# Larger strain groups without a token's own bond, a displacement in two steps, and small loads on ScalarE's queue

**Profile.** The page is one execution under the profiler, slowest core; times in us unless marked ns, Lnnn a source line. Parts: engine busy times, 40 slices in busy tenths (PEclk is TensorE's granted clock), DMA queues, the critical chain, the costliest instruction groups (busy, mean ns, idle before and its releaser), DMA issues.

```text
span 825.4 us, 12727 instructions; the slowest of 8 cores (809.1 to 825.4 us)
## 1 busy us (share of the span) xinstructions
PE 523.3 (63%) x4105; PEld 262.6 (32%) x4105; DVE 630.6 (76%) x835; ACT 660.2 (80%) x699; POOL 138.2 (17%) x129
## 2 busy tenths in 40 slices
PE   0746426264785851574497758671587778896986
PEld 0422213021333320131143523330254353452653
DVE  4484533997979588878898988869998899775561
ACT  0497974999899999998879999989999999640321
POOL 3152020021010101220002024101200222111022
PEclk9978867565887975686689879875789899898999
DMA  9759883076220011976102029584304543739111
GB/s 186 120 93 172 203 154 88 0 150 132 64 52 1 26 52 19 175 144 133 41 14 64 27 58 211 106 151 102 65 23 69 115 114 62 155 57 179 43 52 51
DMA packets 148948, 76.84 MB, mean 93 GB/s; under 512 B 131523, under 2 KB 132947, under 8 KB 148628
## 3 DMA queue, kind: packets, MB, share of 16 engines
q1 hardware_dynamic: 141508, 64.59, 35.9%
q0 software_dynamic: 7376, 11.44, 9.2%
HBM read 44.33 MB, written 19.01 MB: 77 GB/s over the span
## 4 chain that ended last, share of the span: by engine, by line
ACT 25%; PE 23%; DVE 19%; issue 14%; DMA 14%; SPq 3%; POOL 1%; DVEq 1%; ACTq 0%; POOLq 0%
ACT s_ring L921 14%; DVE s_ring L724 9%; ACT s_ring L915 7%; PE ps_q L1126 4%; PE ps_q L1145 4%; DMA s_wb<-Ebuf 4%; PE ps_x L1076 3%; PE ps_q L1032 3%; PE ps_q L1157 3%; DMA s_bd<-BD 2%; DMA Ebuf<-s_w 2%; PE ps_q L1170 2%; DMA s_lnfm<-s_tokT 2%; DVE s_xk L808 2%; SPq L624 2%
## 5 line engine op out<-in xcount | busy, mean ns | idle before, releaser
L724 DVE TENSOR_TENSOR s_ring<-s_D 128x2048 bf16<-128x2048 bf16 x256 | 320.4, 1278 | 31.5 <-PE ps_x L1076 29.6
L921 ACT ACTIVATE s_ring<-s_ring,s_pcols 128x512 bf16<-128x512 bf16 (+1 forms) x384 | 297.4, 857 | 2.8 <-DVE s_ring L724 2.7
L915 ACT ACTIVATE s_ring<-s_ring,s_bdmgc 128x2048 bf16<-128x2048 bf16 x128 | 247.9, 1994 | 17.1 <-DVE s_ring L724 17.0
L1076 PE MATMUL ps_x<-s_ring,s_bd 128*32 128x256 bf16 (+1 forms) x1536 | 98.7, 371 | 191.7 <-ACT s_ring L921 98.8
L1076 PEld LDWEIGHTS ps_x<-s_ring,s_bd 128*32 128x32 bf16 x1536 | 35.4, 103 | 246.2 <-issue 244.3
L553 POOL TENSOR_TENSOR s_rs<-s_ve,s_mhalf 128x1 f32<-128x1 f32 (+2 forms) x34 | 37.5, 1102 | 448.5 <-DVE s_ve L680 448.5
L1126 PE MATMUL ps_q<-s_wcp,s_stage 128*128 128x512 bf16 x256 | 76.0, 455 | 15.9 <-DVE s_stage L782 15.9
L1145 PE MATMUL ps_q<-s_xk,s_wk 128*128 128x256 bf16 x512 | 70.9, 303 | 9.3 <-DVE s_xk L808 9.3
L1032 PE MATMUL ps_q<-s_wval,s_lnfm 128*128 128x512 bf16 x224 | 65.1, 448 | 12.9 <-DMA s_lnfm<-s_tokT 12.9
L541 POOL TENSOR_TENSOR s_x<-s_th,s_x 128x512 f32<-128x512 f32 x32 | 45.1, 1411 | 140.8 <-DVE s_th L826 140.7
L1170 PE MATMUL ps_q<-s_wv,s_kact 128*128 128x512 bf16 x256 | 65.7, 407 | 4.0 <-ACT s_kact L954 4.0
(11 more groups left out here) (104 smaller groups left out, 603.6 us busy)
## 6 DMA issues: line engine op xcount, KB each, us to landing
s_x<-xs SPq DMA_DIRECT2D x19, 512.0 KB, 5.7
out<-s_x SPq DMA_DIRECT2D x16, 512.0 KB, 3.2
s_xt<-xs SPq DMA_DIRECT2D x13, 512.0 KB, 4.9
VALbuf<-s_stage SPq DMA_DIRECT2D x16, 256.0 KB, 4.0
s_v<-VALbuf SPq DMA_DIRECT2D x16, 256.0 KB, 4.7
Ebuf<-s_w SPq DMA_DIRECT2D x16, 256.0 KB, 4.0
s_wval<-W_val POOLq DMA_DIRECT2D x8, 256.0 KB, 8.7
s_wcp<-W_cproj POOLq DMA_DIRECT2D x8, 256.0 KB, 7.3
```

Source lines behind the costliest of these rows:

```text
L724: e.tensor_tensor(AP(s_ring[:, :].tensor, ring(G), [[NR * 2048, 128], [2 * w, n], [w, 2], [1, w]]), AP(d, 2 * pi * DW + 1 + j0, [[row, 128 ...
L915: e.activation(out=at, in_=at, func=AF.Gelu, bias=s_bdmgc[:, 0:1]).then_inc(a_act, 1)
L921: k = e.activation(out=at, in_=at, func=AF.Gelu, bias=s_pcols[:, j:j + 1])
L1076: i = e.matmul(ps_x[32 * cg:32 * cg + 32, w * ht:w * ht + w], s_bd32[:, pi * 128 + v * 32:pi * 128 + v * 32 + 32], s_ring[:, at + ht * w:a ...
```

**Timings so far.**

| what | us |
|---|---|
| time, median of 3 runs (lowest to highest) | 825.61 (822.59 to 834.8) |
| the profiled execution's own time; span of its slowest core | 826.89; 825.4 |
| ScalarE (ACT) busy | 660.2 (80%) |
| VectorE (DVE) busy | 630.6 (76%) |
| TensorE (PE) busy; its weight loads (PEld) | 523.3 (63%); 262.6 (32%) |
| VectorE's subtractions into the ring (L724), 256 | 320.4, idle before them 31.5 |
| chain that ended last: ScalarE, TensorE, VectorE, issue, DMA | 25%, 23%, 19%, 14%, 14% |

**Task.**

```
x = x + attn(layernorm(x));  x = x + ffn(layernorm(x))     # x: 2 x 8192 x 1024, f32
attn, 16 heads, each token t over the window j of its 64 last tokens, itself among them:
  disp = x @ W_disp (16 per head), val = x @ W_val (64 per head)
  strain[t, j] = disp[t - 63 + j] - disp[t]
  bond   = gelu(strain @ W_strain + rel_emb[j] @ W_pos) @ W_bond
  damage = sigmoid(gelu(strain @ W_dmg + b_dmg) @ W_dmg_out + b_dmg_out)
  weights = softmax_j(bond - 10 * damage), masked ahead of the sequence
  out = (weights @ val windows) @ W_cproj
ffn: xr, xk = mixes of x and the token before; r = sigmoid(xr @ W_r.T)
  out = r * (relu(xk @ W_k.T) ** 2 @ W_v.T)
```

**Change tried.**

- A group is 4096 columns instead of 2048, the ring has three groups instead of six, and one reduction on TensorE follows each group. In chunks of four tiles a group is one row of window positions, in chunks of two tiles two rows, each with its own subtraction.
- The last window position is the token itself, whose strain is zero. Its subtraction and gelu are left out; its gelu is computed once on a single column (`own`) and read repeatedly by the reduction.
- Displacement is computed in two steps: `disp` (x times `W_disp`), evicted to `s_disp`, then `dsd` (times the block-diagonal weights). The products `wdt` and `wds` of the weights go.
- Identity, `W_disp` and the small weights are loaded in f32 on ScalarE's DMA queue and cast by ScalarE; the loads on SyncE's queue are in a new order.
- There are two staging buffers, and a second buffer `s_lnq` for the normed tiles 4 and 5. The value product's copies to staging are on VectorE for the tiles up to 9.
- The estimates of `plan` are set anew, and it takes steps at most 0.1 us behind the first instead of 0.15 us.

```diff
-BASE = [16 * t for t in FIRST] + [16 * NTILE]
+BASE = [8 * t for t in FIRST] + [8 * NTILE]
-NR = 6
+NR = 3
-AHEAD = 3
+AHEAD = 2
@@ group
-    g, n = divmod(G - BASE[c], 4 * TILES[c])
-    half, q = divmod(n, 2 * TILES[c])
+    g, n = divmod(G - BASE[c], 2 * TILES[c])
+    half, q = divmod(n, TILES[c])
+def rows(G):
+    c, _, _, q = group(G)
+    k = 4 // TILES[c]
+    return range(k * q, k * q + k)
+def partner(G):
+    c, g, _, q = group(G)
+    return g == 3 and q == TILES[c] - 1
+def pair_at(t):
+    return "lnq" if FIRST[1] + 2 <= t < FIRST[1] + 4 else "lnfm"
-LANDING = {"trd": 4.5, "yrd": 4.5, "ldx": 5.0, "vst": 3.0, "dump": 3.5, "read": 3.0, "ldv": 3.3, "ldx1": 3.0, "ldx2": 4.5, "out": 3.0}
+LANDING = {"trd": 2.5, "yrd": 2.5, "ldx": 5.0, "vst": 4.0, "dump": 4.2, "read": 6.8, "ldv": 4.7, "ldx1": 3.0, "ldx2": 5.7, "out": 4.0}
@@ plan
-        add(("sub", G), "dve", 1.19, before, (f"ring{G % NR}",))
-        add(("gelu", G), "act", 1.95 if pi else 2.16 if TILES[c] == 4 else 2.3, (("sub", G),), (), (), 0.0, 60.0)
+        add(("sub", G), "dve", 2.4 * part, before, (f"ring{G % NR}",))
+        add(("gelu", G), "act", (3.7 if pi else 4.35 if TILES[c] == 4 else 5.1) * part, (("sub", G),), (), (), 0.0, 60.0)
-                add(("valev", t, h), "act", 0.6, (("val", t, h),), (), (("val", t, h),), 0.0, 11.0)
+                add(("valev", t, h), "dve" if t < FIRST[3] else "act", 0.6, (("val", t, h),), (), (("val", t, h),), 0.0, 11.0)
+                add(("disp", c, hf), "pe", 2.0, tuple(("trd" if by_dma(("lns", u)) else "lnev", u) for u in (t - 1, t)) + begun,
+                    ("Q",), (), 0.0, 10.0)
+                add(("dispev", c, hf), "dve", 0.69, (("disp", c, hf),), ("disp",), (("disp", c, hf),), 0.0, 10.0)
-                    add(("dsd", c, hf, pi), "pe", 2.0, (("val", t, 1),) + ((("sub", BASE[c - 1] - 1), ("xarg",)) if c > 1 else ()), ("Q",),
-                        ("lnfm0", "lnfm1") if pi else (), 0.0, 10.0)
+                    add(("dsd", c, hf, pi), "pe", 0.35, (("dispev", c, hf),), ("Q",),
+                        ("disp",) if pi else (), 0.0, 10.0)
-        at, key, held = min((x for x in can if x[0] < first + 0.15), key=lambda x: (rank(x[1]), x[0]))
+        at, key, held = min((x for x in can if x[0] < first + 0.1), key=lambda x: (rank(x[1]), x[0]))
@@ gpsimd_program
-        e.dma_start(out=s_ident[:, :], in_=dw["IDENT"][:, :]).then_inc(l_small, 16)
-        weights(s_wd, "W_disp", l_disp)
-        e.dma_start(out=s_bdsd[:, :], in_=dw["BDSD"][:, :]).then_inc(l_small, 16)
-        e.dma_start(out=s_bd32[:, :], in_=dw["BD32"][:, :]).then_inc(l_small, 16)
@@ scalar_program, ahead of its list
+        e.dma_start(out=s_identf[:, :], in_=dw["IDENT"][:, :]).then_inc(l_ident, 16)
+        for h in range(2):
+            e.dma_start(out=s_wdf[:, 1024 * h:1024 * h + 1024].rearrange("p (b f) -> p b f", b=4),
+                        in_=AP(dw["W_disp"].tensor, 4 * h * 128 * 256, [[256, 128], [128 * 256, 4], [1, 256]])).then_inc(l_disp[h], 16)
+        e.dma_start(out=s_bdsdf[:, :], in_=dw["BDSD"][:, :]).then_inc(l_small, 16)
+        e.dma_start(out=s_bd32f[:, :], in_=dw["BD32"][:, :]).then_inc(l_small, 16)
@@ vector_program, sub
-                e.tensor_tensor(AP(s_ring[:, :].tensor, ring(G), [[NR * 2048, 128], [2 * w, n], [w, 2], [1, w]]),
...
+                for v in rows(G):
+                    n = 3 if v == 3 and partner(G) else 4
+                    k = e.tensor_tensor(AP(s_ring[:, :].tensor, ring(G) + 8 * w * (v - rows(G)[0]), [[NR * 4096, 128], [2 * w, n], [w, 2], [1, w]]),
+                                        AP(d, 2 * pi * DW + 1 + offset(G, v, 0), [[row, 128], [4, n], [DW, 2], [1, w]]),
+                                        AP(d, 2 * pi * DW + 64, [[row, 128], [0, n], [DW, 2], [1, w]]),
+                                        ALU.subtract)
+                k.then_inc(v_arg, 1)
@@ vector_program, new
+            elif nm == "valev":
+                _, t, h = st
+                p = 64 if t == HALO else 128
+                b = filled(("val", t, h))
+                at = stage_for(e, ("val", t, h))
+                e.tensor_copy(at[0:p, 512 * h:512 * h + 512], BANK[b][0:p, :]).then_inc(free[b], 1)
@@ scalar_program, gelu and own
-                    at = s_ring[:, ring(G):ring(G) + 2048]
+                    at = s_ring[:, ring(G):ring(G) + 4096 - w * partner(G)]
                     e.activation(out=at, in_=at, func=AF.Gelu, bias=s_bdmgc[:, 0:1]).then_inc(a_act, 1)
                 else:
-                    for i in range(2048 // w):
-                        j = offset(G, i)
+                    for i in range(4096 // w - partner(G)):
+                        j = offset(G, rows(G)[i // 4], i % 4)
+            elif nm == "own":
+                e.wait_ge(free[USE[("pos", 1)][0]], USE[("pos", 1)][1])
+                e.activation(out=s_own[:, 0:1], in_=s_pcols[:, 63:64], func=AF.Gelu)
+                e.activation(out=s_own[:, 1:2], in_=s_bdmgc[:, 0:1], func=AF.Gelu).then_inc(a_own, 1)
@@ tensor_program, dsd
+                e.matmul(BANK[b], s_bdsd[:, 128 * pi:128 * pi + 128], s_disp[:, 0:512], start=True, stop=True).then_inc(full[b], 1)
@@ shared by vector and scalar programs
+    def stage_for(e, key):
+        k, n = USE[("in",) + key[:2]]
+        if key[2] == 0 and n > 1:
+            what, t = STAGED[k][n - 2]
+            if what == "val":
+                e.wait_ge(*stored(t))
+            else:
+                b, m = USE[("cp", t, 1)]
+                e.wait_ge(full[b], m)
+        return s_stage[k]
```

More of the change, by code:

```diff
@@ L70, in add @@
         urgent[key] = rank
[L73 to L76, removed]
+    add(("cident",), "act", 0.3, (), (), (), 8.0)
+    for h in range(2):
+        add(("cwd", h), "act", 1.0, (), (), (), 10.5 + 2.5 * h)
+    add(("csmall",), "act", 0.7, (), (), (), 12.0)
+    add(("pos",), "pe", 1.0, (("cwd", 1),), ("Q", "Q"))
@@ L77, in plan @@
+    add(("own",), "act", 0.3, (("posev",),))
     add(("posev",), "dve", 0.7, (("pos",), ("lns", TILES[0] - 1)), (), (("pos",),))
-    for i in range(8):
-        add(("wds", i), "pe", 0.4, (("wdtev", i // 4),), ("Q",))
-        add(("wdsev", i), "dve" if i % 2 else "act", 0.7, (("wds", i),), (), (("wds", i),))
     for G in range(NGR):
-        (c, g, pi, q), m = group(G), G // 2
-        before = (("gelu", G - NR),) if G >= NR else (("wds", 7), ("posev",))
+        c, g, pi, q = group(G)
+        part = (1 - TILES[c] / 16) if partner(G) else 1.0
+        before = () if G else (("posev",), ("csmall",))
@@ L96, in plan @@
-        if q == 2 * TILES[c] - 1 and pi:
-            before = (("lg", m),) + ((("snorm", FIRST[c - 1] - 1),) if c >= 2 else ())
+        add(("sub", G), "dve", 2.4 * part, before, (f"ring{G % NR}",))
+        add(("gelu", G), "act", (3.7 if pi else 4.35 if TILES[c] == 4 else 5.1) * part, (("sub", G),), (), (), 0.0, 60.0)
+        before = (("gelu", G),) if G else (("gelu", G), ("own",))
+        if q == 0 and not pi:
+            before += (("tanh", c, g),)
+        elif q == 0 and G:
+            before += (("comb", c, g - 1) if g else ("comb", c - 1, 3),)
@@ L98, in plan @@
+        add(("lg", G), "pe", 0.8 if TILES[c] == 4 else 1.1, before, (), (f"ring{G % NR}",), 0.0, 0.0)
+        if q == TILES[c] - 1 and pi:
+            before = (("lg", G),) + ((("snorm", FIRST[c - 1] - 1),) if c >= 2 else ())
             add(("tanh", c, g), "act", 0.28 * TILES[c], before, (), (), 0.0, 0.0)
-        elif q == 2 * TILES[c] - 1:
-            add(("comb", c, g), "dve", 0.3 * TILES[c], (("lg", m), ("tanh", c, g)), (), (), 0.0, 0.0)
+        elif q == TILES[c] - 1:
+            add(("comb", c, g), "dve", 0.3 * TILES[c], (("lg", G), ("tanh", c, g)), (), (), 0.0, 0.0)
@@ L105, in plan @@
             k = (t + 2) % 2
-            begun = (("sub", BASE[c - 1] + 4),) if c and ts == 0 else ()
+            begun = (("sub", BASE[c - 1] + 2),) if c and ts == 0 else ()
             if t >= 4:
@@ L125, in plan @@
+                add(("val", t, h), "pe", 2.25, before, ("Q",) if h else ("Q", "S"),
+                    tuple(f"{pair_at(t)}{k}" for k in (0, 1)) if c and ts % 2 and h else (), 0.0, 11.0)
+                add(("valev", t, h), "dve" if t < FIRST[3] else "act", 0.6, (("val", t, h),), (), (("val", t, h),), 0.0, 11.0)
+            add(("vst", t), "sp", 0.1, (("valev", t, 1),), (), (("in", "val", t),))
             if c and ts % 2:
                 hf = ts // 2
+                begun = (("sub", BASE[c - 1] - 1), ("xarg",)) if c > 1 else ()
+                add(("disp", c, hf), "pe", 2.0, tuple(("trd" if by_dma(("lns", u)) else "lnev", u) for u in (t - 1, t)) + begun,
+                    ("Q",), (), 0.0, 10.0)
+                add(("dispev", c, hf), "dve", 0.69, (("disp", c, hf),), ("disp",), (("disp", c, hf),), 0.0, 10.0)
@@ L136, in plan @@
+            for k in (0, 2, 1, 3):
+                add(("dsd0", k), "pe", 0.25, (("disp0ev", k % 2), ("csmall",)), ("Q",), (), 0.0, 5.0)
```

(95 more changed lines are left out.)

197 lines of the change are left out of this document (91 added, 106 removed).

**Effect.** New time over old: 0.9594, so faster.

The kernel after the change takes 791.33 us (median of 4 runs, 790.23 to 793.12) against 828.97 us (4 runs, 822.59 to 834.8) for the kernel before on the same chip: a ratio of 0.9594, 95% interval 0.9556 to 0.9633, faster by about 4%, some 33 us (791.33 / 0.9594 - 791.33). In some executions of any kernel one die runs at a lower granted clock and takes longer; the ratios, and the times of the experiments, leave these out, so the ratio is not the quotient of the two medians here. The profiled execution's slowest core spans 789.4 us, 36.0 us less than before.

What follows compares the result with a forecast made beforehand. The prediction took ScalarE to bound the kernel, with VectorE close behind. From 825.6 us it subtracted 30 us net of ScalarE work and 8 us at the start, giving 788 us, range 766 to 814.

Steps and rivals of the forecast that it cites:

- What leaves ScalarE: ScalarE's work: joined damage gelus save 18 us, the token's own bond about 8.5, moved value copies 13; together about 40 us.
- One for one, with a quarter back: Work leaving ScalarE shortens the run nearly one for one; a quarter of 40 us returns as ScalarE-VectorE waits, 30 us net.
- the forecast's slower outcome: VectorE waits at moved copies for TensorE while the ring drains: 5 us at eleven tiles, about 842 us; chance 0.06.
- The tail is untouched: The stretch behind the last gelu, about 110 us, was claimed to stay as it was.
- 9 us fuller: VectorE gains copies (15 us) and displacement evictions (5), loses 5 of subtraction and some 6 of start-up; near 90% busy.
- The start: First subtraction can begin near 25 us instead of 37.72, but TensorE's value product still waits for W_val; 8 us counted.

**Why the prediction was right.**

The total was right: 788 us were forecast, 791.33 us measured, inside 766 to 814. The main cause is less ScalarE time between its first and last strain gelu, as forecast: on the slowest cores 31.4 us less busy there with only 2.1 us more idle, beside gelus that begin 8.5 us earlier. With all of this work put back on ScalarE and the rest of the change kept, the kernel took 848.09 us, a ratio of 1.0183 to the kernel before: the gain was gone. Most of it hangs on the move of the value copies out of ScalarE's list: with them alone put back the kernel took 835.34 us, a ratio of 1.0052. That the sum came out is in part luck. Of 40 us that were to leave ScalarE 31.4 did, and of 10 us that were to come back as waits only 2.1 did, so that two errors met at 29.3 us where 30 were forecast.

**What leaves ScalarE.** The forecast counted 40 us from the durations of single instructions: 18 for the joined gelus, 8.5 for the token's own bond, 13 for the copies. The profile shows 31.4 us. Single durations overlap: two gelus of 1.994 us in a row took 3.90 us together before the change, so a joined one of 3.705 us saves 0.195 us, 64 of them 12.5 us and not 18.

```profile
39.05 3.90 ACT L915 ACTIVATE s_ring<-s_ring,s_bdmgc 128x2048 bf16<-128x2048 bf16 x2 [7.77 <-DVE s_ring L724]
```

The Trainium skill (ScalarE: Activation LUTs, What ACT_TABLE_LOAD costs) gives about 93 ns of overlap between activations back to back; the trace agrees (2 x 1.994 - 3.90 = 0.09 us).

**One for one, with a quarter back.** This step failed, for both parts. With the gelu work alone put back, ScalarE was busy 18.0 us more and the kernel took 11 us more (ratio 0.9732 against 0.9594): the rest disappeared in ScalarE's idle time, which fell by 12.7 us. With the value copies alone put back on ScalarE, it was busy only 11.2 us more, and the kernel took 38 us more (ratio 1.0052 against 0.9594), the whole gain. ScalarE stood 52.8 us at the copies, waiting for TensorE's value products. Of these 21.6 us are waits for transposes, which ScalarE has at the logits (21.5 us) when the copies are away; some 31 us are new. So the copies are the part without which the rest gains nothing. Their price was mostly these waits, in the order of steps that `plan` makes with them, and not their duration; on VectorE they wait 4.0 us in all. The forecast had the row with ScalarE's 22.2 us of waits at the copies and used only the duration in it. That row alone doesn't give the price either: with the copies alone moved in the kernel before, ScalarE was busy 11.2 us less and idle 15.8 us more, and nothing was gained.

**The second staging buffer.** The forecast did not weigh it. The copies moved alone in the kernel before, with its one staging buffer, gave nothing (ratio 1.0104). VectorE stood 23.1 us at that buffer, for a store and not for TensorE as the forecast's slower outcome had it; but ScalarE's two longest waits there (16.4 and 10.1 us) came later, behind other steps of VectorE, so the buffer is not shown to be the cause. With one buffer in the kernel after the change 27 us were lost (0.9919), but 18.1 us of it in the tail on the profiled core, where more weighted sums were left. "The tail is untouched" held for the change as a whole (111.2 and 113.0 us), not as a rule.

**VectorE.** It was to end 9 us fuller; it is 1.3 us fuller in the gelu stretch (553.42 to 554.70). It took over the copies and the new evictions as forecast, but its subtractions fell by 17.3 us (320.4 to 303.1) and not by 11 (5 for the token's own bond, 6 for the start-up of 64 instructions). No row shows the 6 us. Two subtractions back to back took 2.35 us and a joined one 2.28, so the joining itself saves about 0.07 us each, 4 us in all; where the rest comes from was not separated.

**The start.** 8 us were forecast, and the first gelu came 8.5 us earlier. That W_val would hold the first logits was right (its product began at 36.22 us, at 37.46 before). Two waits were not foreseen: TensorE stood 12.3 and 20.3 us for transposes that took 8 to 18 us among the weight loads, and ScalarE stood behind it. With those loads held back until the transposes had landed, the two transposes into the second normed buffer took 3.1 to 3.7 us, and the kernel took 781.72 us, 17 us less by the ratios and 9.6 us by the times. How much of the 8.5 us reaches the end is open: with the first loads held back, so that the gelus began 9.5 us later in the mean of the eight cores, the ratio was 0.9613 (0.9537 to 0.9690) against 0.9594, while the spans of the profiled execution were 10.0 us longer.

**What stays open.** The parts don't add up: with gelu work and copies both put back the kernel was 1.8% slower than the one before, so the larger groups, the displacement in two steps, the new buffers and the new order, with ScalarE's work as before the change, cost 15 us (0.018 x 829) net of the earlier start. Which of them does was not tried. Moving a copy or taking a buffer away also gives a new order of all steps, and the share of that order in the 38 and the 27 us, and in the missing gain of the copies moved alone, was not separated.

**What to carry to other kernels.**

On an engine that works through a list in order, a small step that waits for another engine can cost its wait on top of its duration. Look at the idle time ahead of it, and ask which part of it would stand at the next step anyway: of 52.8 us here some 31 were the step's own. Moving it to an engine with slack can pay, but try it with the order and the buffers that it will have: the same move gained nothing in the kernel before. Small transposes by DMA on the critical path are worth keeping clear of bulk loads: holding the loads back for them gained 10 to 17 us here. Sum an engine's saving from its busy time in the stretch, since the durations of neighbours overlap.

**What was not expected of the hardware.**

A DMA transpose of a 128 x 1024 bf16 tile landed in 3.1 to 3.7 us with the weight loads on GpSimd's queue held back, and in 12.1 to 18.2 us beside them, four to five times as long. Joining two subtractions of 2048 columns into one of 4096 on VectorE saved about 0.07 us where they stood back to back (2.35 against 2.28 us), less than joining two gelus on ScalarE (0.195 us). The mean durations alone (2 x 1.284 - 2.330 us) would have said 0.24 us.
